# Eight-core attention block: P times V issued two key tiles at a time, eight P buffers, jobs one to a step

## The diff under test

The P times V products are no longer issued in every step, for the two tiles of the step before. They come at every second step, for the two key tiles of both heads of the two steps before those (`GROUP = 2`). The products of the last two key tiles of a unit move from the head of the next slot to its step 1, and the row-sum matmuls follow behind a group of P times V. The sum of a unit's first half moves into the unit itself, with its two output projections. The P buffers go from four to eight. The V projections that stood at the head of a slot move to steps 2 and 3, the other jobs are spread anew, and the scratch memory of software DMAs is set to 4096 bytes. The numbers of maxima in each step (`MAX_COUNT`) and the transpose at the end of the slot stay.

```diff
--- before.py
+++ after.py
@@ -29,7 +29,8 @@
 SCALE = KD ** -0.5
 EPS = 1e-5
 MASKED = -3.0e38
-P_BUFS = 4
+P_BUFS = 8
+GROUP = 2
 
 
 def tiles_of_unit():
@@ -77,42 +78,47 @@
     pu, nu, nnu = u - 1, u + 1, u + 2
     v_steps = [("vproj", dict(k=2 * (u % 2) + k, u=u - u % 2 + 2)) for k in range(2)] if u - u % 2 + 2 < NP else []
     at_step = {s: [] for s in range(STEPS)}
-    at_step[0] += v_steps[1:]
+    for s, v in zip((2, 3), v_steps):
+        at_step[s].append(v)
     if u % 2 and u + 3 < NP:
-        at_step[4].append(("wvload", dict(u=u + 3)))
-        at_step[8].append(("wv", dict(u=u + 3)))
+        at_step[6].append(("wvload", dict(u=u + 3)))
+        at_step[10].append(("wv", dict(u=u + 3)))
     if u in FFN_BESIDE:
         for s, kind in FFN_AT:
             at_step[s].append((kind, dict(f=FFN_BESIDE[u])))
+    after_pv = {g: [] for g in range(STEPS // GROUP)}
+    after_pv[3] += [("sum", dict(half=0, u=u)), ("norm", dict(half=0, u=u))]
+    for k, s in enumerate((9, 10)):
+        at_step[s].append(("oproj", dict(k=k, u=u)))
     if has_prev:
-        at_step[1] += [("sum", dict(half=1, u=pu)), ("norm", dict(half=1, u=pu))]
-        for k, s in enumerate((4, 5, 9, 10)):
-            at_step[s].append(("oproj", dict(k=k, u=pu)))
+        after_pv[1] += [("sum", dict(half=1, u=pu)), ("norm", dict(half=1, u=pu))]
+        for k, s in enumerate((4, 5)):
+            at_step[s].append(("oproj", dict(k=2 + k, u=pu)))
     if not has_next:
-
-        at_step[7] += [("sum", dict(half=0, u=u)), ("norm", dict(half=0, u=u))]
-        at_step[10] += [("oproj", dict(k=k, u=u)) for k in range(2)] + [("store", dict(k=k)) for k in range(2)]
+        at_step[11] += [("store", dict(k=k)) for k in range(2)]
     if has_after_next:
-        for half, (first, second, added) in enumerate(((2, 3, 4), (5, 6, 7))):
+        for half, (first, second, added, high, low) in enumerate(((0, 1, 2, 4, 5), (5, 6, 7, 8, 10))):
             at_step[first] += [("proj", dict(half=half, part=0, u=nnu))]
             at_step[second] += [("proj", dict(half=half, part=1, u=nnu)), ("rope", dict(half=half, u=nnu))]
             at_step[added] += [("radd", dict(half=half, u=nnu))]
-        at_step[5].insert(0, ("hi", dict(half=0, u=nnu)))
-        at_step[6].insert(0, ("lo", dict(half=0, u=nnu)))
-        at_step[10].append(("hi", dict(half=1, u=nnu)))
+            at_step[high].insert(0, ("hi", dict(half=half, u=nnu)))
+            at_step[low].insert(0, ("lo", dict(half=half, u=nnu)))
     if has_third:
         at_step[0].append(("wload", dict(u=u + 3)))
         at_step[7].append(("whi", dict(u=u + 3)))
     ev = []
     if has_next:
         ev += [("operands", dict(u=nu))]
-    ev += v_steps[:1]
-    if has_prev:
-        ev += last_values(pu)
-        ev += [("sum", dict(half=0, u=pu)), ("norm", dict(half=0, u=pu))]
     for s in range(STEPS):
         qk = [("qk", dict(n=n, u=u)) for n in (2 * s, 2 * s + 1)]
-        pv = [("pv", dict(n=n, u=u)) for n in (2 * s - 2, 2 * s - 1)] if s else []
+        g = s // GROUP
+        pv = []
+        if s % GROUP == GROUP - 1:
+            if g:
+                pv = [("pv", dict(n=n, u=u)) for n in range(2 * GROUP * (g - 1), 2 * GROUP * g)]
+            elif has_prev:
+                pv = last_values(pu)
+            pv += after_pv[g]
 
         count = MAX_COUNT[s] if has_next else 0
         maxima = [("max", dict(idx=sum(MAX_COUNT[:s]) + k, u=nu)) for k in range(count)]
@@ -125,14 +131,12 @@
         ev.append(("mt", dict(u=nu)))
     if has_third:
         ev.append(("wlo", dict(u=u + 3)))
-    if has_after_next:
-        ev.append(("lo", dict(half=1, u=nnu)))
     return ev
 
 
 def last_values(u):
 
-    return [("pv", dict(n=n, u=u)) for n in (2 * STEPS - 2, 2 * STEPS - 1)]
+    return [("pv", dict(n=n, u=u)) for n in range(2 * STEPS - 2 * GROUP, 2 * STEPS)]
 
 
 def ffn(f):
@@ -1021,7 +1025,7 @@
     x = np.asarray(L0_attn_x)
     shared = {n: np.ascontiguousarray(a) for n, a in data.items()}
     per_core = [dict(shared, x=np.ascontiguousarray(x[c:c + 1])) for c in range(CORES)]
-    nc = bacc.Bacc("TRN2", target_bir_lowering=False, num_devices=1)
+    nc = bacc.Bacc("TRN2", target_bir_lowering=False, num_devices=1, dynamic_dma_scratch_size=4096)
     args = {n: nc.dram_tensor(n, a.shape, mybir.dt.from_np(a.dtype), kind="ExternalInput").ap() for n, a in per_core[0].items()}
     out = nc.dram_tensor("out", (B, T, D), F32, kind="ExternalOutput").ap()
     kernel_program(nc, out=out, **args)
```

## What the kernel has to compute

```python
xn = layernorm(x)
def attn(x, W_in, b_in, W_out, b_out):
    proj = x @ W_in.T + b_in                    # q, k, v of 16 heads
    q, k = rope(q, sin, cos), rope(k, sin, cos)
    att = einsum('bhqd,bhkd->bhqk', q, k) / sqrt(64)
    att = where(tril, att, -inf)                # causal
    att = softmax(att)
    y = einsum('bhqk,bhkd->bhqd', att, v)
    return y.reshape(b, t, 1024) @ W_out.T + b_out
def ffn(x, W_r, W_k, W_v, mu_r, mu_k):
    x_prev = shift_down_by_one(x)
    xr = mu_r * x + (1 - mu_r) * x_prev
    xk = mu_k * x + (1 - mu_k) * x_prev
    return sigmoid(xr @ W_r.T) * (relu(xk @ W_k.T) ** 2 @ W_v.T)
out = x + attn(xn) + ffn(xn)
```

## Where the time went without the edit

| what | value |
| --- | --- |
| time, median of 3 runs (lowest to highest) | 438.69 us (438.01 to 442.09) |
| the profiled execution's span, slowest core | 439.1 us |
| spans of the eight cores | 433.2 to 439.1 us |
| TensorE busy, share of the span | 374.6 us, 85% |
| GpSimd busy | 258.9 us, 59% |
| VectorE busy | 241.2 us, 55% |
| ScalarE busy | 164.1 us, 37% |
| granted TensorE clock, 100 to 370 us | 1.00 |
| granted TensorE clock, 400 to 439 us | 0.87 |
| the transposes L490, one a unit, seven of them | first at 126.2, last at 389.8 us |

### One profiled run, no edit

One profiled execution on the slowest core, in us unless ns is written; L12 is line 12 of the kernel. 1 busy time (PEld: TensorE's weight loads), 2 busy tenths in 40 slices (PEclk: granted clock), 3 DMA queues, 4 the chain that ended last, 5 costly groups with the idle time before them and its releaser, 6 DMA issues.

```text
span 439.1 us, 5983 instructions; the slowest of 8 cores (433.2 to 439.1 us)
## 1 busy us (share of the span) xinstructions
PE 374.6 (85%) x1672; PEld 232.1 (53%) x1672; DVE 241.2 (55%) x534; ACT 164.1 (37%) x317; POOL 258.9 (59%) x352
## 2 busy tenths in 40 slices
PE   1288467799979997899899979998999989989975
PEld 1168345576446644664566446645675646644442
DVE  5466278317744775277737752777477745551121
ACT  1413220243334333532353335333645363534411
POOL 4022900237785678457855785578567866665680
PEclk9998877899999999999999999999999999998996
DMA  7700940093009500840085008400830084000011
GB/s 205 215 25 4 233 100 0 14 210 90 1 18 206 114 1 3 194 118 0 10 194 134 2 0 199 114 1 19 188 86 0 0 188 102 1 2 1 0 49 48
DMA packets 17776, 33.89 MB, mean 77 GB/s; under 512 B 4176, under 2 KB 11344, under 8 KB 17744
## 3 DMA queue, kind: packets, MB, share of 16 engines
q1 hardware_dynamic: 17360, 32.47, 30.8%
q0 software_dynamic: 384, 1.05, 1.1%
HBM read 7.22 MB, written 1.05 MB: 19 GB/s over the span
## 4 chain that ended last, share of the span: by engine, by line
PE 48%; POOL 18%; issue 14%; DVE 6%; SPq 5%; ACT 4%; DMA 3%; POOLq 1%; ACTq 0%; DVEq 0%
POOL acc L893 13%; PE y_ps L523 9%; PE g_ps L452 7%; PE m_ps L483 6%; PE st_ps L507 6%; PE st_ps L508 5%; PE g_ps L542 4%; PE g_ps L531 4%; PE g_ps L466 4%; POOL p_sb L878 3%; SPq L937 2%; ACT p_sb L654 2%; POOL rope L869 2%; DMA w_raw<-wqk 1%; PE g_ps L559 1%
## 5 line engine op out<-in xcount | busy, mean ns | idle before, releaser
L893 POOL TENSOR_TENSOR acc<-acc,p_sb 128x512 f32<-128x512 f32 (+3 forms) x160 | 160.0, 1023 | 31.1 <-PE y_ps L523 24.4
L654 ACT ACTIVATE p_sb<-st_ps 128x512 f32<-128x512 f32 (+3 forms) x160 | 71.0, 468 | 151.1 <-POOL acc L893 80.6
L483 PE MATMUL m_ps<-k,q 128*128 128x512 f32 (+1 forms) x192 | 81.4, 439 | 17.1 <-DVE row_max L807 9.9
L803 DVE CUSTOM_DVE_ANT_0 masked<-m_ps,mask_b 128x128 bf16<-128x128 f32 (+3 forms) x128 | 61.3, 487 | 44.5 <-PE m_ps L483 44.5
L507 PE MATMUL st_ps<-q,k 128*128 128x512 f32 (+1 forms) x192 | 70.4, 371 | 9.3 <-ACT p_sb L654 4.3
L483 PEld LDWEIGHTS m_ps<-k,q 128*128 128x128 f32 x192 | 36.9, 193 | 73.9 <-issue 28.8
L523 PE MATMUL y_ps<-p_sb,v 128*64 128x512 f32 (+3 forms) x320 | 68.2, 488 | 7.8 <-ACT p_sb L654 5.1
L508 PE MATMUL st_ps<-q,k 65*128 65x512 f32 (+1 forms) x192 | 66.1, 349 | 0.0
L878 POOL TENSOR_SCALAR_AFFINE_SELECT p_sb<-p_sb 128x128 f32<-128x128 f32 x112 | 35.8, 325 | 43.3 <-ACT p_sb L654 42.6
L807 DVE TENSOR_REDUCE row_max<-m_ps 128x1 f32<-128x512 f32 x64 | 44.0, 688 | 24.1 <-PE m_ps L483 23.0
L507 PEld LDWEIGHTS st_ps<-q,k 128*128 128x128 f32 x192 | 36.3, 189 | 35.3 <-issue 16.1
(11 more groups left out here) (81 smaller groups left out, 486.1 us busy)
## 6 DMA issues: line engine op xcount, KB each, us to landing
q<-parts SPq DMA_DIRECT2D x92, 128.0 KB, 2.4
k<-parts SPq DMA_DIRECT2D x92, 128.0 KB, 2.4
w_raw<-wqk SPq DMA_DIRECT2D x8, 256.0 KB, 3.8
out_acc<-x SPq DMA_DIRECT2D x2, 512.0 KB, 5.3
wo_sb<-wo SPq DMA_DIRECT2D x1, 1024.0 KB, 10.6
wv_raw<-wv SPq DMA_DIRECT2D x4, 256.0 KB, 4.8
out<-out_acc SPq DMA_DIRECT2D x4, 256.0 KB, 2.2
cos_sb<-cos_t SPq DMA_DIRECT2D x1, 512.0 KB, 7.6
```

Of the source, the lines that this page charges most:

```text
L483: mm(m[:, 0:width], q1[s][:, h, P * t:P * t + P], k1[s][:, h, lo:lo + width], start=True, stop=True)\
L654: A(probs(e), st_ps[e.n % 2][:, c0:HALF], ACT.Exp, scale=SCALE).then_inc(exp_done, 1)
L803: ins = nc.vector.tensor_tensor_reduce(out=masked[:, e.idx % 2, 0:width], in0=m_ps[e.idx % 2][:, 0:width], in1=mask_b[:, HALF - width:HALF ...
L893: tt(a, a, probs(e), ALU.add).then_inc(acc_done, 1)
```

## Measured

New time over old: 1.0761, so slower.

| | before | after |
| --- | --- | --- |
| median | 438.35 us | 473.82 us |
| lowest | 437.6 us | 470.86 us |
| ratio, 95% interval | | 1.0761 (1.0715 to 1.0808) |
| profiled execution, span of the slowest core | 439.1 us | 473.1 us |
| TensorE's mean granted clock, by core | 0.957 to 0.969 | 0.898 to 0.913 |

The change made the kernel 7.6% slower.

The account below looks back on a forecast made before the run. It took the chain of waits through GpSimd, with four P buffers, as the bound. 3.5 + 1.2 - 2.4 - 0.5 gave about 1.8 us a unit, 13 us over seven boundaries, perhaps 1 us more: 425 us, between 413 and 438.

Parts of the forecast that it names:

- the 0.5 us for bursts: In the eight units: GpSimd and VectorE get work in bursts, for which 0.5 us a unit was taken off the gain.
- The strongest way it named to the other side: Eight units: GpSimd stays the bound, 2.4 us uncovered in seven slots, grouping's gain lost; about 450 us (slower by over 1%: 0.09).
- Transpose, copy and DMA are exposed, 2.4 us a unit.: Slot's head, from transpose to first score tile: with nothing left to fill it, an estimated 2.4 us a unit is lost.
- TensorE idles 3 to 4 us a unit for the buffer loop.: ScalarE waits for GpSimd to free a P buffer, TensorE for ScalarE; eight buffers cut this, counted as 3.5 us gained.
- Grouping gives 1.2 us a unit.: P times V products: six fewer entries a unit, at an estimated 0.2 us each, gain 1.2 us a unit.
- GpSimd's bursts as the way to a slower kernel: In the units: GpSimd's bursts delay row sums and masks, so its chain stays the bound; part of the 450 us case.

## Review

### Why the prediction was wrong

It forecast 425 us with a range to 438, and 473.8 was measured. Of the terms of its sum, the 0.5 us for bursts was far too small, the gains of the buffers and of the grouping were too good, and the clock of TensorE was in none of them. The strongest way it named to the other side was put at 450 us; by its own terms, 2.4 us uncovered in seven slots and nothing gained, it would have been about 455, and that fell short too.

- **The main cause: the sum and the fillings taken from the slot's head.** The head is the stretch from the transpose of the maxima to the first score tile. In the changed kernel, with the V projections and the last products put back there, 473.8 became 459.9 us; with the first half's row sum and scaling put back there as well, and its output projections moved along, 438.1 us, against 440.1 of the kernel before on the same chip. These two moves bring back the whole loss. What the buffers, the groups, the projections' places and the second half's sum do besides cancels nearly out: eight buffers alone gained 9.4 us, and the grouping with what else was moved took most of it.
- **"GpSimd and VectorE also get bursts, for which I take off another 0.5 us."** This is the step that missed most. What it left out is the price of the first half's sum in step 7, behind a group of products. Its reciprocal takes two passes of ScalarE, VectorE stood 3.21 us at the scaling that waits for it, and the maxima of steps 7 to 9 were queued behind. TensorE has two banks for maxima and stopped. With this sum and its output projections moved back, the kernel was 21.8 us faster, 3.1 us a unit. Where both variants ran at full clock and with a filled head, it was 2.2 us a unit. I had counted what the sums cost TensorE and not what the queue of VectorE holds behind them.
- **"Transpose, copy and DMA are exposed, 2.4 us a unit."** The mechanism and the idle time were right: TensorE waited 2.2 us for the DMA at most heads. But it was priced as idle time alone. At the head at 276 us, with 1.54 us idle ahead of the transpose, 2.20 behind it and 0.27 us of work between, the clock was at 0.50 from 280 to 284, and 2.8 us more were lost there, more than the 2.2 us of the wait. Matmuls that nobody reads, put into those gaps, made the changed kernel 13 us faster though they are added work. Filling the head again brought back 13.9 us, 2.0 a unit. That this is near the 2.4 is in part luck: the last two heads have no V projections to fill them, and still lost 2.6 and 3.4 us to the clock. In the kernel before, the emptied head (with the first half's sum moved to step 7) took 29 us alone, 439.5 to 468.6 us; with its four buffers the gap was up to 5.0 us long, so that is not its price in the changed kernel.
- **"TensorE idles 3 to 4 us a unit for the buffer loop."** It idled 19.4 us over seven units for every cause together, 2.8 a unit, and eight buffers alone removed 6 of these. The kernel with eight buffers and nothing else took 430.2 us, 2.2% faster, 1.3 us a unit. The loop was on the chain of waits, and ScalarE's 70.9 us of waiting was real, but 53 us of it turned into waiting for TensorE. The size of a wait of ScalarE was taken for what it costs.
- **"Grouping gives 1.2 us a unit."** The saving was nearly right: four tiles of 512 columns took 1.87 us in one group against 2.02 in two, the smaller ones 0.16 to 0.20 us less, about 1.0 us a unit in all where 0.2 us for each of six entries was estimated. What failed is that nothing stood against it. Eight buffers with the grouping alone took 437.9 us against 430.2 without it, a loss of 1.1 us a unit. TensorE had 11 us less to do in the seven units and idled 8 us more, on maxima that VectorE had not taken and on row sums whose additions GpSimd had not finished (3.6 us). And most cores lost clock: of two cores of one die, the one that lost 1.7 us to the clock took 426.0 us, the one that lost 8.4 us took 435.7.
- **GpSimd's bursts as the way to a slower kernel.** GpSimd is not in the chain after (1% of it, where it had 18% before). The 3.6 us at the row sums are its part in the grouping's price; the rest of the loss came from VectorE's queue, the DMA of the maxima and the clock.

By these runs the terms of a unit are 1.3 us gained by the buffers, and 1.1, 2.0 and 3.1 us lost by the grouping, the empty head and the sum: 4.9 us lost, 34 us over seven units, where 35.5 were measured. Each was measured in other surroundings, so that they add up this well is in part luck.

What stays open: how the 6.3 us between eight buffers alone (430.2) and the kernel with head and both sums back (436.5) divide between the grouping and the projections' new places. In that kernel TensorE idled 22.6 us over seven units where eight buffers alone idled 13.4, 6 us of the difference ahead of the transposes, where VectorE is late; the subtraction of the low part, 2.2 us long, stands ahead of the last maxima there, and no run keeps its share from that of the grouping. The two are not simply additive, for eight buffers with grouping and the old places took 437.9. Nor does a run move the first half's sum without its output projections.

### What to carry to other kernels

Before moving work away from a point where an engine waits for a chain of transpose, copy and DMA, count that work as cover: what leaves it is paid once as idle time and again as a slower TensorE behind it. Before placing a step whose result goes through a slow engine and back (sum, reciprocal, scaling), look at what stands behind it in the queue of the engine that waits; here the same sum cost 21.8 us more, 5% of the kernel, behind a group of products and ahead of the steps with the most maxima than at the slot's head, which has none. And before batching an engine's work, ask whether what lies between the batches can run on: the groups saved about 1 us a unit, and idle time and clock took more. Last, read a wait's worth from the idle time of the engine that bounds the stretch, not from the wait of the engine that stands in the chain.

### What the runs showed of the hardware

The gaps at the slots' heads cost TensorE its clock: with 1.54 and 2.20 us idle around a transpose, and also with 0.60 and 2.19, the granted clock went to 0.50 (1.2 GHz) behind them. 1.71 us idle ahead of a transpose with V projections right behind it left it at 1.00. 2.19 us idle behind a transpose with 0.02 us ahead of it left it at 1.00 as well, once, in the kernel before with its head emptied. What was lost to the clock behind one head of the changed kernel was 1.7 to 3.9 us, beside a wait of 2.2 to 2.7 us. Filling the gaps with matmuls that nobody reads was a net gain of 13 us.

The cores of one die do not lose the same: in one execution of the kernel with eight buffers and groups, neighbouring cores with the same program lost 8.4 and 1.7 us to the clock over seven units.

Products of 64 output columns for the two heads run side by side: their instructions of 512 columns start in pairs 7 ns apart, a pair every 0.43 us. Entry and exit cost a fixed part: eight such instructions in one group took 1.87 us from start to start, twice four took 2.02.
